# Two expert stages of a transformer kernel: norms by one power, logits in fp32, the residual on ACT, low weight parts on DVE, small first gather groups, and all gathers ahead of all scatters

## What was changed

Expert stages only. (1) DVE makes two numbers from each variance v, v + eps and v(1 + eps2) + eps eps2; one power by POOL gives both the layer norm's root and the product of the two roots, and DVE writes the twice-normed row at once. (2) The router is a small input of its own, ACT writes the transposed rows in full fp32 into `slots`, and PE multiplies fp32 by fp32; the splits go. (3) The residual is one ACT operation a tile, with a stretch and an offset from DVE (`lines`). (4) All low parts are on DVE: three beside the front, one while it waits for the ranks, four behind the shares. (5) The first groups are of 1, 1 and 2 tiles. (6) `source` comes ahead of `owner`. (7) POOL issues 39 gathers, then 39 scatters. (8) SP fetches the experts' pieces right behind x.

```diff
-GROUP_TILES = [range(a, min(a + CT, SLOT_TILES)) for a in range(0, SLOT_TILES, CT)]
-AHEAD_TILES = 12
+GROUP_STARTS = [0, 1, *range(2, CT, CT - 2), *range(CT, SLOT_TILES, CT)]
+GROUP_TILES = [range(a, b) for a, b in zip(GROUP_STARTS, GROUP_STARTS[1:] + [SLOT_TILES])]
...
+def variance_pair(dve, pair, var):
+
+    dve.tensor_scalar(pair[:, 0, :], var, EPS_LN, None, ALU.add)
+    return dve.tensor_scalar(pair[:, 1, :], var, 1.0 + EPS_RMS, EPS_LN * EPS_RMS, ALU.mult, ALU.add)
...
+        def next_group(j):
+
+            for g in range(2, GROUPS_N):
+                if j == max(GROUP_TILES[g][0] - CT + 1, GROUP_TILES[g - 2][-1]):
+                    return g
...
                 for t in range(CT):
-                    hi, lo = x_hi[c % 2][:, t * P:(t + 1) * P], x_lo[c % 2][:, t * P:(t + 1) * P]
-                    mm = three(pe, lg_ps[:, (c - start) * CT + t, :], hi, lo, S.whi[:, router], S.wlo[:, router])
+                    mm = pe.matmul(lg_ps[:, (c - start) * CT + t, :], norm_t(c)[:, t * P:(t + 1) * P], S.router[:, :],
+                                   start=True, stop=True)
...
+            def base(c):
+
+                act.wait_ge(line_done, nth(2, c, 1))
+                for t in range(CT):
+                    n = (c - start) * CT + t
+                    act.activation(S.x[:, n, :], S.x[:, n, :], ACT.Identity, scale=stretch[:, c - start, t:t + 1],
+                                   bias=offset[:, c - start, t:t + 1]).then_inc(base_done, 1)
...
+            def lines(c):
+
+                stat, roots = statistics_of(c)
+                rstd = roots[:, 0, :]
+                dve.wait_ge(rstd_done, nth(1, c, 0))
+                dve.tensor_scalar(stretch[:, c - start, :], rstd, 0.5, 1.0, ALU.mult, ALU.add).then_inc(line_done, 1)
+                dve.scalar_tensor_tensor(offset[:, c - start, :], stat[:, 0:CT, 0], -0.5, rstd, ALU.mult, ALU.mult).then_inc(line_done, 1)
...
             for c in range(start + 2, last + 1):
                 statistics(c)
+                variances(c)
                 apply_norm(c - 1)
-                low_norm(c - 2)
+                lines(c - 1)
+                if load is not None:
+                    load.low(dve, c - start - 2)
...
-            for j in range(AHEAD_TILES):
+            for j in range(SLOT_TILES):
                 gather(j)
             pool.wait_ge(target_done, m + 1)
             for j in range(SLOT_TILES):
                 scatter(j)
-                if inside(j + AHEAD_TILES):
-                    gather(j + AHEAD_TILES)
```

More of the change, by code:

```diff
@@ L33 @@
 MASKED = -1.0e30
+EPS_LN, EPS_RMS = 1e-5, 1e-6
 GU = 2 * HID
@@ L162, in __init__ @@
         S.turn = 1 - S.turn
-        self.xn, self.st, self.mv, self.rstd, self.rms, self.tmp = S.ahead[S.turn]
+        self.xn, self.st, self.mv, self.rstd, self.tmp, self.pair, self.root = S.ahead[S.turn]
         self.S, self.c, self.tiles, self.batches, self.base = S, c, tiles, batches, base
@@ L199, in apply @@
         for t in range(self.tiles):
[L200 to L208, removed]
+            scale = self.root[:, 1, t:t + 1] if self.base else self.rstd[:, t:t + 1]
+            dve.tensor_scalar(self.xn[:, t, :], self.S.x[:, t, :], self.mv[:, t, 0:1], scale,
+                              ALU.subtract, ALU.mult).then_inc(self.nr_done if self.base else self.xn_done, 1)
+def variance_pair(dve, pair, var):
+    dve.tensor_scalar(pair[:, 0, :], var, EPS_LN, None, ALU.add)
+    return dve.tensor_scalar(pair[:, 1, :], var, 1.0 + EPS_RMS, EPS_LN * EPS_RMS, ALU.mult, ALU.add)
 class AheadRanks(Ahead):
@@ L358, in low @@
             src, cols = self.plain(n)
-            eng.tensor_tensor(S.wlo[:, cols], src, S.whi[:, cols].bitcast(FP32), ALU.subtract).then_inc(done, 1)
+            eng.tensor_tensor(S.wlo[:, cols], src, S.whi[:, cols].bitcast(FP32), ALU.subtract).then_inc(self.w_lo, 1)
     def split(self, eng, n):
[L363 to L370, removed]
+        eng.wait_ge(self.w_lo, n + 1)
     def constants(self, pool):
         S = self.S
-        for n, (tile, value) in enumerate(((S.minus_half, -0.5), (S.eps_ln, 1e-5), (S.eps_rms, 1e-6))):
+        for n, (tile, value) in enumerate(((S.minus_half, -0.5), (S.eps_ln, EPS_LN))):
             pool.memset(tile[:, :], value).then_inc(self.zeros, 1)
@@ L404, in sem @@
             return sems[n]
-        xn = [sb(f"xn{i}", [P, CT, D]) for i in range(2)]
         room = sb("room", [P, TOPK, TILES, D])
@@ L816, in _ @@
                 statistics(start)
-                load.scalars(dve)
-                load.low(dve, ROUTER)
+                variances(start)
                 dve.wait_ge(load.rest_in, 16 * (CHUNKS - 1))
-                dve.wait_ge(load.zeros, 5)
             statistics(start + 1)
+            variances(start + 1)
             if load is not None:
                 apply_norm(start)
+            lines(start)
             for c in range(start + 2, last + 1):
                 statistics(c)
+                variances(c)
                 apply_norm(c - 1)
-                low_norm(c - 2)
+                lines(c - 1)
+                if load is not None:
+                    load.low(dve, c - start - 2)
             apply_norm(last)
-            low_norm(last - 1)
-            low_norm(last)
+            lines(last)
+            if load is not None:
+                load.scalars(dve)
+                load.low(dve, 2)
+                dve.wait_ge(load.zeros, 4)
+            route()
             if load is not None:
                 load.low(dve, 3)
-            route()
             places()
@@ L838, in _ @@
             if load is not None:
-                load.low(dve, 6)
+                for n in range(4, PLAIN):
+                    load.low(dve, n)
             slot_low(0)
+            slot_low(1)
             for j in range(SLOT_TILES + 2):
@@ L895, in _ @@
                 load.constants(pool)
-            rstds(own[0])
-            rstds(own[1])
             for c in own:
-                base(c)
-                if c + 2 <= last:
-                    rstds(c + 2)
-            if load is not None:
-                for n in POOL_PIECES:
-                    load.low(pool, n)
+                rstds(c)
             pool.wait_ge(source_done, m + 1)
@@ L1984, in macaron @@
         S.up = sb("up", [96, UCOLS], F32R)
[L1985 removed]
+        S.minus_half, S.eps_ln = (sb(n, [P, 2 * CT]) for n in ("minus_half", "eps_ln"))
         S.nc, S.turn = nc, 0
[L1987 to L1988 removed]
+        S.ahead = [[sb(f"ahead_{n}{i}", [P, (i + 1) * CT] + w) for n, w in (("xn", [D]), ("st", [6]), ("mv", [2]), ("rstd", []), ("tmp", []))]
+                   + [sb(f"ahead_{n}{i}", [P, 2, CT]) for n in ("pair", "root")] for i in range(2)]
         S.low_rank = sb("low_rank", [96, 2 * SEQ], F32R)
```

182 lines of the change are left out of this document (81 added, 101 removed).

## What the kernel has to compute

```python
def experts(x):                                   # 8 experts, 352 hidden, top 2
    normed = x * rsqrt(mean(x * x) + 1e-6) * norm_weight
    probs = softmax(normed @ router_weight.T)
    topk_w, topk_idx = top_k(probs, 2); topk_w /= sum(topk_w)
    combine = sum(one_hot(topk_idx, 8) * topk_w[..., None], axis=-2)
    for e in range(8):
        gate, up = split(normed @ gate_up_weight[e].T)
        moe_out += combine[..., e, None] * ((silu(gate) * up) @ down_weight[e].T)
    return x + clip(residual_alpha, -0.5, 2.0) * moe_out

x = x + 0.5 * experts(layernorm(x))
x = x + attention(layernorm(x))
x = x + 0.5 * experts(layernorm(x))               # the same weights
x = x + 0.5 * channel_mix(layernorm(x)); x = x + shifted_gates(layernorm(x))
x = x + 0.5 * channel_mix(layernorm(x))
```

## Baseline

| | before |
|---|---|
| median of 3 runs | 668.42 us |
| profiled execution | 669.06 us, its span 667.2 us |
| PE busy | 480.6 us, 72% of the span |
| PEld (weight loads) busy | 427.1 us, 64% |
| DVE busy | 468.4 us, 70% |
| ACT busy | 310.0 us, 46% |
| POOL busy | 315.0 us, 47% |

### Profiler output for the unedited kernel

The page is one execution under the profiler, slowest core; times in us unless marked ns, Lnnn a source line. Parts: engine busy times, 40 slices in busy tenths (PEclk is TensorE's granted clock), DMA queues, the critical chain, the costliest instruction groups (busy, mean ns, idle before and its releaser), DMA issues. The chain is left out here.

```text
span 667.2 us, 13443 instructions
## 1 busy us (share of the span) xinstructions
PE 480.6 (72%) x3826; PEld 427.1 (64%) x3826; DVE 468.4 (70%) x1306; ACT 310.0 (46%) x637; POOL 315.0 (47%) x387
## 2 busy tenths in 40 slices
PE   0711899898148999999996623998894186988476
PEld 0701788887047888888884623998893064877354
DVE  5695586666557999999995573776563756899545
ACT  3530654444346777777763401554342252544132
POOL 5776577775142222232222506677763141677440
PEclk9999999999558999999998555999897587989868
DMA  5242221121400000000000101111123200000002
GB/s 194 64 151 98 75 52 53 52 53 36 134 1 2 2 1 0 0 0 1 3 2 17 47 1 39 44 52 53 53 49 87 63 0 0 1 0 1 0 0 64
DMA packets 24790, 25.84 MB, mean 39 GB/s; under 512 B 3585, under 2 KB 20738, under 8 KB 24738
## 3 DMA queue, kind: packets, MB, share of 16 engines
q1 hardware_dynamic: 14944, 12.61, 6.3%
q0 software_dynamic: 4992, 10.23, 5.5%
q10 hardware_dynamic: 4802, 2.34, 1.2%
HBM read 16.91 MB, written 8.26 MB: 38 GB/s over the span
## 5 line engine op out<-in xcount | busy, mean ns | idle before, releaser
L884 POOL DMA_INDIRECT moe_slots<-rows_in,moe_source x78 | 77.0, 987 | 48.6 <-DVE moe_source L761 25.5
L890 POOL DMA_INDIRECT rows_out<-moe_slots,moe_target x78 | 76.8, 985 | 42.1 <-DVE moe_slots L800 28.4
L923 PE MATMUL psum<-whi,moe_x_hi 128*128 (+1 forms) x188 | 69.8, 371 | 9.9 <-issue 6.4
L1296 DVE TENSOR_REDUCE attn_block_max<-psum 128x3 f32<-128x384 f32 x128 | 67.7, 549 | 3.0 <-PE psum L1070 2.6
L564 PE MATMUL psum<-dn,moe_h_hi 128*128 (+1 forms) x234 | 65.2, 347 | 3.5 <-DVE moe_slots L800 3.5
L791 DVE TENSOR_TENSOR moe_hid<-psum,moe_silu 128x352 f32<-128x352 f32 x78 | 40.8, 523 | 35.4 <-PE psum L925 31.8
L925 PE MATMUL psum<-whi,moe_x_lo 128*128 (+1 forms) x188 | 63.4, 337 | 0.0
L924 PE MATMUL psum<-wlo,moe_x_hi 128*128 (+1 forms) x188 | 63.4, 337 | 0.0
L1425 POOL CAST attn_k_head<-attn_k_st 32x256 fp32r<-32x256 f32 x64 | 25.9, 404 | 77.1 <-DVE attn_k_st L1290 50.9
L632 ACT ACTIVATE moe_silu<-psum 128x352 f32<-128x352 f32 x78 | 36.3, 465 | 54.3 <-PE psum L925 54.1
L795 DVE TENSOR_TENSOR moe_h_lo<-psum,moe_h_hi 128x384 fp32r<-128x384 f32 x78 | 43.4, 557 | 17.5 <-ACT moe_h_hi L637 16.9
(11 more groups left out here) (259 smaller groups left out, 1453.4 us busy)
## 6 DMA issues: line engine op xcount, KB each, us to landing
stage<-in_weights SPq DMA_DIRECT2D x8, 544.0 KB, 4.3
moe_room<-rows_out SPq DMA_DIRECT2D x16, 256.0 KB, 4.7
rows_in<-moe_room ACTq DMA_DIRECT2D x7, 256.0 KB, 2.3
moe_slots<-rows_in,moe_source POOLq DMA_INDIRECT x78, 2.5
rows_out<-moe_slots,moe_target POOLq DMA_INDIRECT x78, 2.3
x<-in_x SPq DMA_DIRECT2D x4, 256.0 KB, 4.8
out_x<-x SPq DMA_DIRECT2D x4, 256.0 KB, 2.3
stage<-in_weights SPq DMA_DIRECT2D x2, 352.0 KB, 3.5
```

Source lines behind the costliest of these rows:

```text
L884: pool.indirect_dma_start(slots[:, j, :], None, S.rows_in, bass.IndirectOffsetOnAxis(ap=source[:, j:j + 1].bitcast(mybir.dt.uint32), axis=0))\
L890: pool.indirect_dma_start(S.rows_out, bass.IndirectOffsetOnAxis(ap=target[:, j:j + 1].bitcast(mybir.dt.uint32), axis=0), slots[:, j, :], N ...
L923: pe.matmul(out, whi, hi, start=True, stop=False)
L1296: dve.reduce_max(block_max[:, 2 * u + s, :], score_ps[:, s, :].rearrange("p (k q) -> p k q", q=P), axis=AX.X, negate=True).then_inc(N["max ...
```

## On the chip

Change in run time: -4.9%.

The changed kernel takes 634.99 us (median of 4 runs, 632.44 to 638.18) against 667.87 before (four runs, the three named at the start among them): ratio 0.951, 95% interval 0.9458 to 0.9563. Six more runs beside the experiments gave 635.19 (632.15 to 638.52), ratio 0.9494 (0.9465 to 0.9522). The profiled execution took 638.18 us, the longest of its four, and its span is 635.5, so the two spans are 31.7 us apart.

What follows compares the result with a forecast made beforehand. Fronts were bound by DVE's longest chain, loops by POOL's alternating gathers and scatters. Savings of 18.4 us in stage one and 16.0 in stage two, 34.4 together, took the profiled 669.06 to 634.7; forecast 634.5, range 627 to 648.

Steps and rivals of the forecast that it cites:

- stage one up to the first hidden product: Stage one's front and loop start: first hidden product at 57.5 instead of 70.9, 13.4 us earlier.
- stage one's loop: Stage one's 39-tile loop: 5 us less, since PE no longer waits for gathers.
- stage two, attention's end to third hidden product: Stage two's front and loop start, set by gathers: tile 2's hidden product at 408.8 instead of 418.84, 10.0 us earlier.
- stage two's loop from there: Stage two's loop: 36 tiles at about 2.21 instead of 2.38 us, 6 us less without waits for gathers.
- Fronts: Before each loop, norms and logits get shorter: routing 5.8 us earlier in stage one, 7.3 in stage two.
- an fp32 matmul costs two passes: Logits on PE: 0.43 us a matmul, 1.7 a chunk instead of 2.6; rival four passes, 647 us, 8 in 100.
- The small operations: DVE's norms in the fronts: four operations over 128x4 cost 0.45 us a chunk, bounds 0 to 0.8.
- Weights set stage one's start: Stage one's loop start: piece 7 waits for a stage buffer, then transfer, split and residual; first hidden product at 57.5.
- low part 4: DVE's late low part in stage one, behind ten small operations, ends at 46.7; only then can piece 7 be fetched.
- Starvation: Both loops: PE waits for gathers alternating with scatters; gathers first save 5 and 6 us. Own-pace rival: 645.5, 12 in 100.
- Scatters are hidden: Ends of both loops: POOL's late scatters finish before the loop's own last scatter, by 9 us and by 2.
- the contention with DVE's low parts: Stage one: by the shared-port rule, four late low parts stop POOL's gathers for 5.8 us, which fits into 9.

Runs made afterwards that it cites:

- Four buffers: Changed kernel with four stage buffers instead of three, so the last expert piece is fetched earlier: 635.66 us.
- the early residual: Changed kernel with the residual of the last two chunks ahead of ACT's split of the last expert piece instead of behind it: 635.81 us.
- the two runs that tell it apart: Changed kernel with 12 gathers ahead, then scatters and gathers in turn: 644.88 us; kernel before with all gathers, then all scatters: 660.16 against 668.56 us.

## Looking back

### Why the prediction was right

634.5 was forecast and 635.0 measured. By its terms, with the profiled executions (their spans):

| term | forecast | traces |
|---|---|---|
| stage one up to the first hidden product | -13.4 | 70.86 to 56.66: -14.2 |
| stage one's loop | -5 | 91.2 to 87.7: -3.5 |
| stage two, attention's end to third hidden product | -10.0 | 55.85 to 45.50: -10.35 |
| stage two's loop from there | -6 | 85.8 to 80.9: -4.9 |
| attention, and all behind stage two | 0 | +0.4 and +0.8 |
| sum | -34.4 | -31.7 |

That the two times lie 0.5 us apart is in part luck. Both starts came out larger than forecast (by 0.8 and 0.35 us) and both loops smaller (by 1.5 and 1.1), and the kernel's own runs lie up to 6 us apart. The mechanisms are what the runs bear out.

**Fronts.** The routing came 7.4 and 8.3 us earlier instead of 5.8 and 7.3. PE ends the front and an fp32 matmul costs two passes, as assumed. The small operations were mis-sized: four of 128x4 cost DVE 0.3 us a chunk (0.17 long, 0.07 or 0.08 from one to the next), not 0.45, and a transposed chunk occupies PE for 0.9 us, not 1.1. Stage one's second chunk also began 0.27 us earlier (8.03 instead of 8.30).

**Weights set stage one's start.** Four buffers move the first hidden product from 56.7 to 52.0, the early residual to 6.3 us behind the split: the chain that the prediction named. Its sizes were off both ways: low part 4 ended at 44.37 instead of 46.7, but from there to the first hidden product it took 12.3 us instead of 10.8 (3.97 instead of 3.55 until the piece is there, 3.08 instead of 2.56 for the residual, 4.13 instead of 3.4 from x_hi on).

**Starvation** was forecast at 11 us, lies at 8.4 in the two traces, and cost 9.7 and 8.4 in the two runs that tell it apart. The mechanism was right, the size 1.3 to 2.6 us too large. In stage two the undisturbed pace was put at 2.21 us a tile, from one group at 2.19, while 36 tiles without a wait for a gather take 2.25 (80.9 / 36). In stage one 5 was a choice between bounds; with gathers and scatters in turn again it is 5.0 (92.7 - 87.7).

**Scatters are hidden**, and the contention with DVE's low parts (2.9 us of the 5.8 that were weighed) fits under the weights' wait in stage one. With four buffers it no longer does.

**The clock** has no term in the prediction. In both traces of the changed kernel PE transposes tiles 4 to 7 of stage two 42.5 us behind the attention. In the first the clock was 1.00 ahead of this wait (385 to 387) and 0.50 behind it, and the third hidden product follows 3.0 us behind the transposes; in the second it was 0.50 ahead (386 to 388) and 1.00 behind it, and 2.2 us follow. Behind stage two the clock goes with the 4.6 us between the traces.

The profiled executions are 31.7 us apart where the sum has 34.4; the medians are 32.9 apart. The kernel's runs spread over 6 us, and the traces by 4.6 us behind stage two alone, so this difference can't be told apart further.

### What to carry to other kernels

Read a loop's starvation from the gaps between its results, against the pace of undisturbed groups, and not from the sum of the direct waits, which here showed 7.1 us of 9.7. When a stage starts earlier, ask what sets its start next: here a fetch that waits for a buffer, and behind it an operation that had no hurry. Work moved to an engine's waits isn't free where it stands in one unbroken row beside the gathers that another engine issues.

### What the runs showed of the hardware

A gather issued by POOL doesn't get in while DVE runs fp32 subtractions back to back: one that starts beside such a row ends 0.81 to 0.83 us behind the last of them (47.73 behind 46.91, 49.16 behind 48.35, 381.14 behind 380.32; and 60.04 behind 59.21 in the earlier trace rows), whether six, eight, four or two stand in the row. A gather that starts 0.29 to 0.50 us ahead of the row isn't held: it takes 0.94 to 0.96 us (0.95 at 42.65 before a row at 43.02, and at 376.80 before one at 377.30). Where each subtraction waits for the one before, three gathers got in, and took 1.35 to 1.67 us. The Trainium skill ("SBUF — State Buffer", Terms) has the port pair of DVE and GpSimd held for a whole instruction; the runs agree that POOL is blocked and not slowed, and show that a row without gaps blocks it as one instruction would.
